# A decoder layer on one core: q and k projected transposed, and their score stacks filled by DMA instead of PE transposes

**Profiler page.** How to read it: one execution, slowest core, us unless ns; L and a number is a source line. 1 busy time by engine, 2 the same in 40 slices (tenths; PEclk the granted TensorE clock), 3 DMA queues, 4 the chain that set the end, 5 groups by cost and what they waited for, 6 DMA issues and landing times.

```text
span 855.0 us, 15682 instructions
## 1 busy us (share of the span) xinstructions
PE 771.0 (90%) x4916; PEld 627.9 (73%) x4917; DVE 565.9 (66%) x1501; ACT 335.2 (39%) x703; POOL 230.3 (27%) x312
## 2 busy tenths in 40 slices
PE   3879899998999998899989784699999999999994
PEld 3757677786778776787767453588888888888884
DVE  3866878776778758787678754256566656666663
ACT  4324455533555624665247542122222222222221
POOL 0513116332335324253342304002111111111121
PEclk9969999999999999999999997699999999999998
DMA  9900110001200002000024322000101110011010
GB/s 321 271 26 1 50 51 2 2 1 50 98 1 0 0 0 99 0 0 0 0 88 139 130 91 74 12 13 34 37 13 37 37 36 29 34 37 37 25 37 3
DMA packets 24245, 40.92 MB, mean 48 GB/s; under 512 B 6407, under 2 KB 8455, under 8 KB 24208
## 3 DMA queue, kind: packets, MB, share of 16 engines
q1 hardware_dynamic: 21408, 32.07, 11.6%
q0 software_dynamic: 2800, 8.43, 2.5%
HBM read 26.81 MB, written 14.46 MB: 48 GB/s over the span
## 4 chain that ended last, share of the span: by engine, by line
PE 79%; DVE 10%; ACT 4%; issue 4%; DMA 2%; POOL 1%; DVEq 0%; POOLq 0%; ACTq 0%; SPq 0%
PE A L416 11%; PE A L417 11%; PE A L418 11%; PE B L470 5%; PE num L503 4%; PE C L490 4%; PE B L616 4%; PE den L503 4%; PE B L448 3%; PE C L458 3%; PE num L416 2%; PE num L418 2%; PE num L417 2%; PE C L418 2%; PE C L416 2%
## 5 line engine op out<-in xcount | busy, mean ns | idle before, releaser
L416 PE MATMUL A<-arena 128*128 128x384 f32 (+2 forms) x472 | 180.9, 383 | 8.8 <-DVE arena L1178 3.8
L417 PE MATMUL A<-arena 128*128 128x384 f32 (+2 forms) x472 | 173.5, 368 | 0.0
L418 PE MATMUL A<-arena 128*128 128x384 f32 (+2 forms) x472 | 173.4, 367 | 0.0
L1020 DVE CUSTOM_DVE_ANT_0 B<-B,cst 128x128 f32<-128x128 f32 (+3 forms) x256 | 120.5, 515 | 27.8 <-PE B L470 26.1
L1251 DVE TENSOR_TENSOR arena<-B,arena 128x512 fp32r<-128x512 f32 x77 | 52.9, 688 | 79.7 <-ACT arena L801 79.7
L416 PEld LDWEIGHTS A<-arena 128*128 128x128 f32 x472 | 91.0, 193 | 18.1 <-DVE arena L1178 4.2
L735 ACT ACTIVATE probsA<-C 128x512 f32<-128x512 f32 (+1 forms) x128 | 62.3, 492 | 94.1 <-PE C L490 93.4
L417 PEld LDWEIGHTS A<-arena 128*128 128x128 f32 x472 | 91.1, 193 | 9.1
L418 PEld LDWEIGHTS A<-arena 128*128 128x128 f32 x472 | 90.6, 192 | 9.3
L490 PE MATMUL C<-arena 128*128 128x256 f32 (+2 forms) x256 | 88.1, 364 | 6.0 <-ACT arena L723 4.2
L735 ACT ACTIVATE probsB<-C 128x384 f32<-128x384 f32 (+1 forms) x128 | 48.4, 385 | 72.6 <-PE C L490 72.4
(11 more groups left out here) (162 smaller groups left out, 1558.8 us busy)
## 6 DMA issues: line engine op xcount, KB each, us to landing
probsB<-sorted_rows SPq DMA_DIRECT2D x20, 256.5 KB, 2.6
sorted_rows<-ybuf SPq DMA_DIRECT2D x20, 256.0 KB, 3.9
x_in<-in_x_dram SPq DMA_DIRECT2D x4, 1024.0 KB, 6.2
rows<-in_x_dram SPq DMA_DIRECT2D x4, 1024.0 KB, 5.4
x_in<-in_ctx_dram SPq DMA_DIRECT2D x2, 1024.0 KB, 7.7
qk_turned<-in_ctx_dram SPq DMA_DIRECT2D x2, 1024.0 KB, 5.4
stk<-in_L_attn_w_qkv_dram SPq DMA_DIRECT2D x2, 768.0 KB, 10.2
rows<-in_L_attn_w_o_dram SPq DMA_DIRECT2D x1, 1024.0 KB, 12.8
```

The lines of the kernel that those rows point to most:

```text
L416: pe.matmul(o, l_hi, r_hi, start=first, stop=False)
L417: pe.matmul(o, l_hi, r_lo, start=False, stop=False)
L418: return pe.matmul(o, l_lo, r_hi, start=False, stop=last)
L1020: a = dve.tensor_tensor_reduce(scores, scores, mask[:, S - w:S], 1.0, -3.0e38, ALU.add, ALU.max, mx[:, qt, h:h + 1])
```

**Starting point.**

| what | before |
|---|---|
| timed, median (lowest to highest) | 857.58 us (856.96 to 858.37) |
| span of the profiled execution | 855.0 us |
| TensorE busy in the span | 771.0 us, 90% |
| VectorE, ScalarE, GpSimd busy in the span | 565.9, 335.2, 230.3 us |
| granted TensorE clock, mean | 0.970 |
| chain that ended last: TensorE, VectorE, ScalarE | 79%, 10%, 4% |
| one batch of the loop, 206.2 to 321.7 us | 115.5 us |
| TensorE, VectorE, ScalarE, GpSimd busy in it | 108.64, 86.00, 57.40, 43.38 us |

**Computes.**

```python
x = _layernorm(x + attn(x, w_qkv, b_qkv, w_o, b_o))
x = _layernorm(x + xattn(x, itok, ctx, ctx, ctx))
x = _layernorm(x + ffn(x, w_up, w_down, w_gate, w_expert))

# inside attn (H = 16 heads, hd = 32)
qkv = (x @ w_qkv + b_qkv).reshape(B, S, H, 3 * hd).transpose(0, 2, 1, 3)
q, k, v = jnp.split(qkv, 3, axis=-1)
q = q * cos + rotate_half(q) * sin
k = k * cos + rotate_half(k) * sin
logits = where(causal, q @ k.T / sqrt(hd), -9e15)
attn = softmax(logits) @ v
out = attn.transpose(0, 2, 1, 3).reshape(B, S, D) @ w_o + b_o
```

**Change tried.** q and k are projected transposed: the weights are the stationary operand, and one bank receives 128 rows (four heads of 32) for 512 tokens. ScalarE adds the bias while it copies the bank into `rope`; VectorE swaps the halves of each 32 rows with a shuffle; GpSimd multiplies by the tables; VectorE adds; ScalarE and VectorE split. Six DMAs for each head, all on the queue of SyncE, then copy the high and low parts from `rope` into the rows of `qstack` and `kstack`. v is projected for 8 heads at once, half of the token tiles in one step and half in the next; its bias is added to the attention output. The PE transposes of q and k and the copies behind them are gone. `rope` has two buffers, the rotary tables are 512 columns wide each, and the weights are split by q, k and v.

```diff
-            sp.dma_start(cst[:], const).then_inc(const_loaded, 16)
+            sp.dma_start(cst[:, 0:C_SIN], const[:, 0:C_SIN]).then_inc(const_loaded, 16)
             sp.dma_start(x_in[:], x_v[0]).then_inc(x_loaded, 16)
             w_v = w_qkv.rearrange("(k p) (g n) -> g p k n", p=P, g=G)
             sp.dma_start(raw_qkv[0], w_v[0]).then_inc(wqkv_loaded[0], 16)
-            sp.dma_start(bias[:], b_qkv.rearrange("(o n) -> o n", o=1).broadcast_to([P, 3 * D])).then_inc(bias_loaded, 16)
-            sp.dma_start(bo[:], b_o.rearrange("(o n) -> o n", o=1).broadcast_to([P, D])).then_inc(bias_loaded, 16)
-            for g in range(1, G):
+            sp.dma_start(raw_qkv[1], w_v[1]).then_inc(wqkv_loaded[1], 16)
+            sp.dma_start(cst[:, C_SIN:NCONST], const[:, C_SIN:NCONST]).then_inc(tables_loaded, 16)
+            sp.dma_start(tid[:], itok.rearrange("b (t p) -> p (b t)", p=P), allow_slow_non_contiguous=True).then_inc(ids_loaded, 16)
+            sp.dma_start(raw_wo, w_o.rearrange("(k p) n -> p k n", p=P)).then_inc(wo_loaded, 16)
+            sp.dma_start(bo[:], b_o.rearrange("(o n) -> o n", o=1).broadcast_to([P, D])).then_inc(bo_loaded, 16)
+            for g in range(2, G):
+                sp.wait_ge(w_split, 3 * (g - 1))
                 sp.dma_start(raw_qkv[g], w_v[g]).then_inc(wqkv_loaded[g], 16)
-            sp.dma_start(raw_wo, w_o.rearrange("(k p) n -> p k n", p=P)).then_inc(wo_loaded, 16)
-            sp.dma_start(tid[:], itok.rearrange("b (t p) -> p (b t)", p=P), allow_slow_non_contiguous=True).then_inc(ids_loaded, 16)
-
+
+            def stack_rows(s, h):
+
+                src, q, k = rope[h * HD:(h + 1) * HD, s % 2], qstack[s % 2], kstack[s % 2]
+                for dst, r, c, part in ((k, 0, 1, 1), (q, 0, 0, 1), (k, 1, 1, 0), (q, 1, 0, 1), (k, 2, 1, 1), (q, 2, 0, 0)):
+                    sp.dma_start(dst[r * HD:(r + 1) * HD, h, :].bitcast(F32), src[:, c, part, :]).then_inc(stacked[s % 2][h], 16)
+
+            def stack_step(s):
+                sp.wait_ge(rope_lo, 2 * s + 2)
+                for h in range(GH):
+                    if s >= 2:
+                        sp.wait_ge(c_done, nC_score(s - 2, J - GH + h) + 1)
+                    stack_rows(s, h)
+
+            stack_step(0)
+            stack_step(1)
...
-            def project(g, tt, n, ks):
-
-                if ks[0] == 0:
-                    pe.wait_ge(a_read, n - 1)
-                cols = slice(g * GW, (g + 1) * GW)
+            def project(g, c, use, half):
+
+                if half in (0, None):
+                    bank_free(use)
+                ks = range(KT) if half is None else range(half * KT // 2, (half + 1) * KT // 2)
+                cols = slice(g * P, (g + 1) * P)
                 for k in ks:
-                    mm = three(ringA[tt % 2][:, 0:GW], xT_hi[:, k, tt * P:(tt + 1) * P], xT_lo[:, k, tt * P:(tt + 1) * P],
-                               wqkv_hi[:, k, cols], wqkv_lo[:, k, cols], k == 0, k == KT - 1)
-                if ks[-1] == KT - 1:
+                    mm = three(bankA_of(use)[:], wq_hi[:, k, c, cols], wq_lo[:, k, c, cols], xT_hi[:, k, :], xT_lo[:, k, :],
+                               k == 0, k == KT - 1)
+                if half in (1, None):
                     mm.then_inc(a_done, 1)
 
-            def q_transposes(s, g, tt):
-
-                if tt % 2 == 0:
-                    pe.wait_ge(rope_lo, 2 * s + tt // 2 + 1)
-                n = nB_stack(s, tt)
-                if n >= 2 if isinstance(n, int) else True:
-                    pe.wait_ge(b_read, n - 1)
-                for h in range(GH):
-                    mm = pe.transpose(ringB[tt % 2][0:AUXROW, h * P:(h + 1) * P], stk[:, 0, tt, h, :], ident)
-                mm.then_inc(b_done, 1)
-
-            def k_transposes(s, g, tt):
-
-                n = nC_stack(s, tt)
-                if n >= 2 if isinstance(n, int) else True:
-                    pe.wait_ge(c_read, n - 1)
-                r = ringC[nC_odd(nC_stack, s, g, tt)]
-                for h in range(GH):
-                    mm = pe.transpose(r[0:AUXROW, h * P:(h + 1) * P], stk[:, 1, tt, h, :], ident)
-                mm.then_inc(c_done, 1)
-
-            def score_max(s, g, m):
-
+            def project_v(g, use, half):
+
+                if half in (0, None):
+                    bank_free(use)
+                cols = slice(g // 2 * 2 * P, (g // 2 + 1) * 2 * P)
+                for i in range(2) if half is None else (half,):
+                    tt = 2 * (g % 2) + i
+                    for k in range(KT):
+                        mm = three(bankA_of(use)[:, i * 2 * P:(i + 1) * 2 * P], xT_hi[:, k, tt * P:(tt + 1) * P],
+                                   xT_lo[:, k, tt * P:(tt + 1) * P], wq_hi[:, k, 2, cols], wq_lo[:, k, 2, cols], k == 0, k == KT - 1)
+                if half in (1, None):
+                    mm.then_inc(a_done, 1)
+
+            def score_max(b, g, m):
+
+                s = step(b, g)
                 h, part = m // len(MAX_PARTS), MAX_PARTS[m % len(MAX_PARTS)]
-                pe.wait_ge(b_read, nB_score(s, m) - 1)
-                if m == 0:
-                    pe.wait_ge(b_read, nB_stack(s, TT - 1) + 1)
-                    pe.wait_ge(c_read, nC_stack(s, TT - 1) + 1)
+                if nB_score(s, m) >= 2 if isinstance(s, int) else True:
+                    pe.wait_ge(b_read, nB_score(s, m) - 1)
+                if m % len(MAX_PARTS) == 0:
+                    pe.wait_ge(stacked[g % 2][h], 96 * stacked_before(b, g) + 96)
...
-                    if more >= 1 and u < TT:
-                        q_transposes(s + 1, g + 1, u)
-                        k_transposes(s + 1, g + 1, u)
-                    if more >= 2:
-                        for i in project_halves(u):
-                            half = range(0, KT // 2) if i % 2 == 0 else range(KT // 2, KT)
-                            project((g + 2) % G, i // 2, nA_qkv(b, g, i // 2), half)
+                    if more >= 2 and u in PROJECT_UNIT:
+                        c, half = PROJECT_UNIT[u]
+                        if g == 2 and u == 0:
+                            pe.wait_ge(a_read, DVE_LOOP + DVE_BATCH * b + TT)
+                        if c < 2:
+                            project((g + 2) % G, c, step_qkv(b, g, c), half)
+                        else:
+                            project_v((g + 2) % G, step_qkv(b, g, c), half)
...
+            pe.wait_ge(a_read, TT)
             pe.wait_ge(w_split, 1)
-            for tt in range(TT):
-                project(0, tt, TT + tt, range(KT))
+            project(0, 0, (None, TT), None)
             pe.wait_ge(w_split, 2)
-            for tt in range(2):
-                project(1, tt, 2 * TT + tt, range(KT))
...
+            def projected(g, c, use):
+
+                act.wait_ge(a_done, nA_of(use) + 1)
+                act.activation(rope[:, g % 2, c, 0, :], bankA_of(use)[:], ACT.Identity, bias=bqkv[:, g % G, c:c + 1]).then_inc(a_copied, 1)
+
+            def projected_v(g, use):
+
+                act.wait_ge(a_done, nA_of(use) + 1)
+                act.copy(vv[:, g % G // 2, 2 * (g % 2):2 * (g % 2) + 2, :],
+                         bankA_of(use)[:].rearrange("p (t n) -> p t n", t=2)).then_inc(a_copied, 1)
+
+            def stack_hi(s, g, c):
+
+                act.wait_ge(rope_sum, 2 * s + c + 1)
+                act.copy(rope[:, g % 2, c, 1, :].bitcast(F32R), rope[:, g % 2, c, 0, :]).then_inc(rope_hi, 1)
...
+                        if u in (2, 4):
+                            projected(g + 2, u // 2 - 1, step_qkv(b, g, u // 2 - 1))
+                        if u == 6:
+                            stack_hi(s + 2, g, 0)
+                        if u == 8:
+                            projected_v(g + 2, step_qkv(b, g, 2))
+                        if u == 9:
+                            stack_hi(s + 2, g, 1)
...
+            b_v = b_qkv.rearrange("(g h c d) -> h c d g", g=G, h=GH, c=3)
+            for h in range(GH):
+                for c in range(3):
+                    act.dma_start(bqkv[h * HD:(h + 1) * HD, :, c], b_v[h, c], allow_slow_non_contiguous=True).then_inc(bias_loaded, 16)
...
+            def turned(s, g, c):
+
+                pool.wait_ge(rope_swap, 2 * s + c + 1)
+                for part, table in ((1, cos_t), (0, sin_t)):
+                    a = rope[:, g % 2, c, part, :]
+                    pool.tensor_tensor(a, a, table, ALU.mult).then_inc(rope_mul, 1)
...
+            def swapped(n_act, g, c):
+
+                hold(dve, dve_passed, a_copied, n_act + 1)
+                dve.stream_shuffle(rope[:, g % 2, c, 1, :], rope[:, g % 2, c, 0, :], SWAP).then_inc(rope_swap, 1)
+
+            def rotated(s, g, c):
+
+                dve.wait_ge(rope_mul, 4 * s + 2 * c + 2)
+                a = rope[:, g % 2, c, 0, :]
+                dve.tensor_tensor(a, a, rope[:, g % 2, c, 1, :], ALU.add).then_inc(rope_sum, 1)
+
+            def rotated_lo(s, g, c):
+
+                dve.wait_ge(rope_hi, 2 * s + c + 1)
```

(251 more changed lines are left out.)

190 lines of the change are left out of this document (48 added, 142 removed).

**After the run.** The kernel now needs 1.5% less time.

The changed kernel takes 845.14 us (842.85 to 846.39, four runs) against 857.75 us before: ratio 0.985 (95% interval 0.983 to 0.987), 12.6 us faster. The forecast was 809 us, so about a quarter of the expected gain came. One run of the kernel with earlier maxima (the last experiment) fell in a slow state of the chip, 964.97 us at a mean granted clock of 0.732, and is left out of its time.

The account below looks back on a forecast made before the run. The prediction took TensorE to set the pace in the attention steps: 857.6 - 52 (transposes) + 15 (waits for maxima) - 8 (start) = 812, leaning to 809 us as VectorE may start its maxima early; range 790 to 828.

Parts of the forecast that it names:

- The transposes take 3.5 us of a step, on the path that sets the end: Attention steps on TensorE: removing eight groups of four PE transposes saves 3.5 us in each of 15 steps, 52 us.
- TensorE waits for maxima, about 1 us a step: Attention steps: TensorE was expected to wait for VectorE's maxima, about 1 us a step, 15 us in all given back.
- 13.3 us of VectorE beside 10 us of TensorE: Units 4 to 11 of a step: maxima with read-outs, 9.8 us, plus about 3.5 us of rotation work, beside TensorE's roughly 10.
- priced every operation of the rotation at 0.7 us: VectorE's shuffle, two sums and two remainders of 128x512 in a step: about 3.5 us, by a copy's 0.7 us.
- 8 us gained at the start: Start of the kernel: eight transpose groups go, split weights and bias loads eat part; 8 us gained, vanished waits included.
- 24 copies in one queue: Stack copies of a step: at 1 us an issue they need 24 of 25 us, kernel about 895 us; slower 0.05.

Follow-up runs that it names:

- the last experiment: The changed kernel with scores for the maxima and the maxima in units 2, 2, 3, 3, 4, 5, 6, 7 in place of 4, 4, 5, 5, 6, 6, 7, 7: 833.45 us.

**Why the prediction was wrong in size.**

**The main cause.** The direction was right (12.6 us faster); the forecast of 48.6 us was not, because TensorE did not hold the steps by itself. VectorE's queue took back much of what the transposes' removal gave: in the changed kernel VectorE's shuffle of k stands ahead of the first maximum and waits for ScalarE, and TensorE waits for maxima, 26.3 us in the 15 attention steps that prepare a later one. With nothing but that shuffle moved behind the first three maxima these waits fell to 11.0 us and the kernel took 825.5 us in place of 845.1, 19.6 of the 36 us that were missing. Of the rest, 8 us is the gain forecast for the start, which did not come.

**"The transposes take 3.5 us of a step, on the path that sets the end": wrong in "on the path".** TensorE's busy share of 108.6 in 115.5 us was read as its being the only limit. With three quarters of the transposes left out of the kernel before (39 us by their spacing) it took 843.8 us, a gain of 14.2 us, 36%. In that run TensorE's busy time in the 15 steps fell by 26.5 us, and its waits rose by 12.2 us, 7.6 of them for ScalarE's copy of the auxiliary rows (4.2 to 11.8). So the transposes partly filled time in which TensorE would otherwise have waited for the chain from VectorE's last sum over ScalarE's split copies to the auxiliary rows. With seven eighths of the last four of these copies left out too it took 834.4 us, and the wait for the auxiliary rows fell to 4.3 us. The changed kernel moves the split copies out of that chain, and its own order makes another wait: TensorE's busy time in its 15 steps fell by 39.2 us and its waits rose by 23.6.

**"TensorE waits for maxima, about 1 us a step": the mechanism right, the size wrong.** These waits were 26.3 us in the 15 steps, against 2.1 before. The forecast set 13.3 us of VectorE beside 10 us of TensorE; in a step of 25.89 us, VectorE goes from the first maximum at 261.39 to the last at about 273.6, 12.2 us. But it assumed that VectorE would start early, and it starts 2.4 us after TensorE has begun the first scores (259.00). It also priced every operation of the rotation at 0.7 us, and the first sum took 1.79 us. The steps gave 14.65 us in all, 1.0 us each, in place of the 2.5 us forecast (3.5 less 1). VectorE's order is as costly as its amount: narrowing its shuffles, sums and remainders to a sixteenth (825.7 us) gave no more than moving one shuffle (825.5 us). In these two kernels a step without transposes of x and output projection comes down to 23.05 and 22.72 us. What holds it there was not isolated; VectorE and TensorE still wait for each other in both.

**"8 us gained at the start": nothing came.** TensorE has its first scores for the maxima at 41.62 us, against 46.04 before, but VectorE takes the first maximum only at 47.67: counts of the sort, six weight remainders and the second step's rotation stand ahead of it in its queue. TensorE's timeline after:

```profile
41.62 1.09 PE L512 MATMUL B<-arena 96*128 96x256 f32 x3
48.45 1.64 PE L512 MATMUL B<-arena 96*128 96x512 f32 x3 [5.74 <-DVE mx L1051]
```

These 5.74 us use up the lead of 4.4 us, and the first step's maxima end as late as before (57.81 and 57.72 us). The granted clock also was lower there, 0.50 from 41 to 58.4 us against 0.76 before; what that cost was not isolated. The 3.4 us lost behind the steps were not forecast, and no run isolated them; TensorE waits there 2.0 us for a weight matrix whose load took 9.96 us.

**"24 copies in one queue" as the way to slower: rightly held unlikely.** The fear was that issuing a step's copies would take 24 us. The 384 copies of 64 KB land in 2.0 us each (median), the 24 issues of one step took 15.81 us in the queue, 0.66 us each and not 1 us, and with an eighth of the bytes the kernel took the same 845.4 us. The Trainium skill (SBUF — State Buffer, section "SBUF: two separate sides") says that engine ports and DMA ports of SBUF cannot contend with each other; this run agrees.

**The clock was not in the sum.** Two steps of the same kind in the changed kernel, by stretch (duration, busy time of TensorE, its loads, VectorE, ScalarE, GpSimd, then the granted clock as a share of 2.4 GHz):

```profile
363.71:388.00 24.29, 21.21 (x148) 14.71 (x149) 16.27 (x47) 12.05 (x23) 12.84 (x12) 1.00 0.26 65
248.71:274.60 25.89, 22.81 (x148) 15.72 (x149) 16.26 (x47) 12.05 (x23) 12.79 (x12) 0.93 0.25 61
```

The second lasts 1.6 us longer at a mean granted clock of 0.93. The lower clock lies near its start:

```profile
250.00:252.00 2.00, 2.00 (x25) 1.36 (x18) 0.39 (x1) 1.26 (x1) 2.00 (x2) 0.50 0.40 98
```

0.50 is the lower of the two levels, 1.2 GHz, and it came ahead of the waits for maxima of that step (1.02 us, ending at 262.19, and 0.69 us at 268.67). The first step has the same waits (1.03 and 0.69 us) and a clock of 1.00, and before both steps TensorE had waited 1.27 us. So these waits do not tell the two apart, and why the clock fell in one of them stays open. Over the 15 steps the mean is 0.97, against 0.99 before, which by TensorE's 359 us of work is some 7 us (an estimate from these figures). But the clock is not the main cause: with the shuffle moved the mean was 0.96, and the kernel 19.6 us faster.

**What to carry to other kernels.**

A busy engine is not yet the one that sets the pace: before pricing work that is removed from it, look for chains through other engines that would then be exposed, and leave the work out once to see what it pays. When an operation moves to an engine with an in-order queue, its place counts as much as its length: ask what it waits for there, and what stands behind it that was ready. Put work whose input comes late behind work whose input is already there.

**What was unexpected of the hardware.**

VectorE's sum of two SBUF operands of 128x512 took 0.69 us (at 270.20) or 1.79 us (at 264.13), in one step. The slow one ran while GpSimd multiplied (260.39 to 265.37) and ended at 265.92, about half a microsecond after it; the maxima, which read a score bank, kept their usual times (0.70 us for 512 columns beside GpSimd at 262.88). The mean of the sums in the 15 steps was 1.25 us, about 0.55 us above 0.69 for each of two sums in a step, which the forecast did not have. The Trainium skill (SBUF — State Buffer, section "SBUF: two separate sides") says that VectorE, with two SBUF inputs, and GpSimd take a shared port pair as a lock for a whole instruction; this trace agrees in both durations. What that costs the kernel by itself was not tried.

VectorE did not pass a waiting instruction: the maxima, whose first scores TensorE had begun at 259.00, stayed behind the shuffle of k that waited until 260.74, and the first ran at 261.39. The Trainium skill (PSUM — Partial Sum Buffer, section "Engine vs sequencer instructions") calls the queues of ScalarE, VectorE and GpSimd strict FIFO, and the 19.6 us that a changed order alone gave agree with it.
